# Block flips moved from TensorE to VectorE, and one transposition of key rows instead of two

### Which function is being tuned?

```python
def step(W, qkv):                      # the recurrence, over 4096 positions, for 2 sequences
    q_t, k_t, v_t = qkv
    y_t = jnp.einsum('bds,bs->bd', W, q_t)
    pred = jnp.einsum('bds,bs->bd', W, k_t)
    err = pred - v_t
    W = W - 0.01 * err[:, :, None] * k_t[:, None, :]
    return (W, y_t)

xn = _layernorm(x)                     # x is 2 x 4096 x 512, float32
h = _layernorm(xn) * gamma + beta
keys, values, queries = h @ Wk.T + bk, h @ Wv.T + bv, h @ Wq.T + bq   # 64, 512 and 64 wide
s = xn + ys                            # ys: the outputs of the recurrence
g = _silu(ffn(xn))                     # sigmoid(xr @ W_r.T) * (relu(xk @ W_k.T)**2 @ W_v.T)
out = x + s * g                        # xr, xk: mixes of xn with its row before
```

### What was edited?

In levels 1 to 5, whose blocks are at most 32 wide, `ypick[:, 1]` is flipped by VectorE's transpose, which turns each 32x32 block in place, instead of TensorE's; level 6 stays as it was. ScalarE then copies only the product, 128 columns, in these levels. The seed of `x_ps` is written to PSUM by VectorE directly, and the matmul with the identity that put it there is gone; one matmul by a zero state ahead of the loop opens the sum in that bank. The key rows of each chunk are transposed once, and ScalarE writes the version with exchanged halves with two copies of 64 partitions each.

```diff
@@ -68,6 +68,8 @@
     assert B == 2 and KQ == P
     NT = B * S // TT
     LEVELS = 6
+    FLIPS = 5
+    assert 2 ** FLIPS == 32
     assert 2 ** (LEVELS + 1) == C
 
     x_v = x.rearrange("b (n q) d -> b n q d", q=TT)
@@ -141,7 +143,6 @@
         qn = sb("qn", [P, J, 2 * DS], F32R)
 
         kqT = sb("kqT", [P, J, 4, C], F32R)
-        KQT_OUT = (slice(0, 3), slice(1, 4))
         KQT_Q = (0, 3)
         KQT_KQ = (slice(0, 2), slice(1, 4, 2))
         IS_K = (1, 0)
@@ -253,6 +254,7 @@
         at_lo = sem("at_lo")
         xT_mm = sem("xT_mm")
         turned = sem("turned")
+        flipped = sem("flipped")
         x_up = sem("x_up")
         t_hi = sem("t_hi")
         t_lo = sem("t_lo")
@@ -611,7 +613,10 @@
             def kqT_copy(t, j):
                 act.wait_ge(kqT_mm, t.nth(J, j + 1))
                 src = (b_ps, a_ps)[j]
-                copy(kqT[:, j, KQT_OUT[t.par]], src[:, 0:3 * C].rearrange("p (k q) -> p k q", k=3)).then_inc(kqT_ev, 1)
+                copy(kqT[:, j, KQT_KQ[t.par]], src[:, 0:2 * C].rearrange("p (k q) -> p k q", k=2))
+                keys = src[:, IS_K[t.par] * C:(IS_K[t.par] + 1) * C]
+                copy(kqT[0:DS, j, 2], keys[DS:2 * DS])
+                copy(kqT[DS:2 * DS, j, 2], keys[0:DS]).then_inc(kqT_ev, 1)
 
             def v_high(t, j):
                 act.wait_ge(v_ev, t.nth(J, j + 1))
@@ -623,7 +628,10 @@
 
             def turned_blocks(t, i):
                 act.wait_ge(xT_mm, t.nth(LEVELS, i))
-                copy(turn, a_ps[:, 0:2 * C].rearrange("p (k q) -> p k q", k=2)).then_inc(turned, 1)
+                if i <= FLIPS:
+                    copy(ox, a_ps[:, 0:C]).then_inc(turned, 1)
+                else:
+                    copy(turn, a_ps[:, 0:2 * C].rearrange("p (k q) -> p k q", k=2)).then_inc(turned, 1)
 
             def t_high(p):
                 act.wait_ge(t_done, p.nth(1, 1))
@@ -998,12 +1006,18 @@
                 dve.wait_ge(z_parts, t.nth(1, 1))
                 dve.wait_ge(seed_sum, t.nth(1, 1))
                 V.tensor_tensor(z_sum, ypick[:, 0], ypick[:, 1], ALU.add).then_inc(z_done, 1)
-                V.tensor_tensor(z[:, 0], z[:, 0], ident, ALU.add).then_inc(seeded, 1)
+                V.tensor_tensor(x_ps[:, 0:C], z[:, 0], ident, ALU.add).then_inc(seeded, 1)
                 dve.wait_ge(z_done, t.nth(1, 1))
                 V.tensor_tensor(z[:, 1], z_sum, couple[:, 1], ALU.mult).then_inc(z_begun, 1)
                 dve.wait_ge(seeded, t.nth(1, 1))
-                V.tensor_tensor(ypick, z[:, 0].unsqueeze(1).to_broadcast([P, 2, C]), pick[:, 0],
+                V.tensor_tensor(ypick, x_ps[:, 0:C].unsqueeze(1).to_broadcast([P, 2, C]), pick[:, 0],
                                 ALU.mult).then_inc(picked, 1)
+                flip(t, 1)
+
+            def flip(t, i):
+
+                dve.wait_ge(picked, t.nth(LEVELS, i))
+                V.transpose(lastT, ypick[:, 1]).then_inc(flipped, 1)
 
             def masked_rest(t):
 
@@ -1016,6 +1030,8 @@
                 dve.wait_ge(x_up, t.nth(LEVELS, i - 1))
                 V.tensor_tensor(ypick, x_ps[:, 0:C].unsqueeze(1).to_broadcast([P, 2, C]), pick[:, i - 1],
                                 ALU.mult).then_inc(picked, 1)
+                if i <= FLIPS:
+                    flip(t, i)
 
             def inverse_done(p):
 
@@ -1385,8 +1401,8 @@
                         pe.wait_ge(t_lo, t.nth(1, 0))
                 dst = (b_ps, a_ps)[j]
                 rows = ak[t.par][:, j].bitcast(F32)
-                sources = [rows[:, 4 * DS:6 * DS], rows[:, 6 * DS:8 * DS]]
-                sources.insert((0, 2)[t.par], qn[:, j].bitcast(F32))
+                sources = [rows[:, 4 * DS:6 * DS]]
+                sources.insert((0, 1)[t.par], qn[:, j].bitcast(F32))
                 for k, source in enumerate(sources):
                     last = nc.tensor.transpose(dst[:, k * C:(k + 1) * C], source, ident)
                 last.then_inc(kqT_mm, 1)
@@ -1407,15 +1423,18 @@
                 if i == 1:
                     pe.wait_ge(at_ev, t.nth(1, 1))
                     pe.wait_ge(z_begun, t.nth(1, 1))
-                    nc.tensor.matmul(x_ps[:, 0:C], ident, z[:, 0], start=True, stop=False, skip_group_check=True)
                 if i == 2:
                     pe.wait_ge(z_cut, t.nth(1, 1))
-                mm(a_ps[:, 0:C], z[:, i], ypick[:, 0], True, True)
-                nc.tensor.transpose(a_ps[:, C:2 * C], ypick[:, 1], ident).then_inc(xT_mm, 1)
+                last = mm(a_ps[:, 0:C], z[:, i], ypick[:, 0], True, True)
+                if i > FLIPS:
+                    last = nc.tensor.transpose(a_ps[:, C:2 * C], ypick[:, 1], ident)
+                last.then_inc(xT_mm, 1)
 
             def double_blocks(t, i):
 
                 pe.wait_ge(turned, t.nth(LEVELS, i))
+                if i <= FLIPS:
+                    pe.wait_ge(flipped, t.nth(FLIPS, i))
                 nc.tensor.matmul(x_ps[:, 0:C], lastT, ox, start=False, stop=False,
                                  skip_group_check=True).then_inc(x_up, 1)
 
@@ -1645,6 +1664,11 @@
                 kv_half(t, 1, 0)
                 kv_half(t, 1, 1)
 
+            def open_sum():
+
+                nc.tensor.matmul(x_ps[:, 0:C], s_hi[0][:, 0:P], s_hi[0][:, 0:C], start=True, stop=False,
+                                 skip_group_check=True)
+
             def zero_states(times):
                 for _ in range(times):
                     for i in range(2):
@@ -1652,6 +1676,7 @@
                                          skip_group_check=True)
 
             pe.wait_ge(dve_zero, 1)
+            open_sum()
             zero_states(7)
             for j in range(J):
                 xn_transposes(Tile(0, 0), j)
```

### What did one profiled run look like?

How to read it: one execution, slowest core, us unless ns; L and a number is a source line. 1 busy time by engine, 2 the same in 40 slices (tenths; PEclk the granted TensorE clock), 3 DMA queues, 4 the chain that set the end, 5 groups by cost and what they waited for, 6 DMA issues and landing times.

```text
span 1178.2 us, 21530 instructions
## 1 busy us (share of the span) xinstructions
PE 1161.1 (99%) x7000; PEld 1023.9 (87%) x7000; DVE 936.1 (79%) x1957; ACT 681.8 (58%) x1466; POOL 574.4 (49%) x629
## 2 busy tenths in 40 slices
PE   8799999999999999999999999999999999999998
PEld 6688888888888888888888888888888888888886
DVE  8778877778878788777788777788787887777874
ACT  7555556555566555556555665555655555665553
POOL 2644455545445444455354554454554445553534
PEclk9899999999999999999999999999999999999999
DMA  5111110111101111101111101111011111011100
GB/s 199 37 45 55 45 49 24 45 53 45 53 19 53 45 53 45 53 18 53 45 53 45 38 33 45 53 45 53 18 53 45 53 45 53 19 53 45 35 28 36
DMA packets 29797, 55.40 MB, mean 47 GB/s; under 512 B 2384, under 2 KB 3024, under 8 KB 29776
## 3 DMA queue, kind: packets, MB, share of 16 engines
q1 hardware_dynamic: 28800, 54.53, 12.8%
q10 hardware_dynamic: 976, 0.60, 0.2%
HBM read 38.35 MB, written 16.78 MB: 47 GB/s over the span
## 4 chain that ended last, share of the span: by engine, by line
PE 96%; DVE 3%; issue 0%; ACT 0%; POOL 0%; POOLq 0%; DVEq 0%
PE f_ps L1247 64%; PE y_ps L1247 8%; PE s_ps L1480 6%; PE a_ps L1247 5%; PE x_ps L1419 4%; PE f_ps L1281 2%; PE b_ps L1449 2%; PE a_ps L1414 2%; PE b_ps L1391 1%; PE a_ps L1391 1%; PE f_ps L1301 1%; DVE act L918 1%; PE x_ps L1410 1%; PE b_ps L1426 0%; DVE bn L878 0%
## 5 line engine op out<-in xcount | busy, mean ns | idle before, releaser
L424 POOL TENSOR_TENSOR v_lo<-v,v_hi 128x512 fp32r<-128x512 f32 x64 | 82.7, 1292 | 317.4 <-ACT v_hi L533 317.4
L1017 DVE TENSOR_TENSOR ypick<-x_ps,pick 128x256 f32<-128x256 f32 x160 | 68.0, 425 | 141.2 <-PE x_ps L1419 138.3
L533 ACT ACTIVATE turn<-a_ps 128x256 f32<-128x256 f32 x192 | 73.1, 381 | 134.5 <-PE a_ps L1414 134.5
L1247 PE MATMUL f_ps<-xkT_hi,wfk_lo 128*128 128x256 f32 x512 | 150.0, 293 | 0.0
L918 DVE SCALAR_TENSOR_TENSOR mix<-xt,rest_mu,mix 128x256 f32<-128x256 f32 x128 | 131.3, 1048 | 19.4 <-ACT mix L533 19.4
L1247 PE MATMUL f_ps<-xkT_lo,wfk_hi 128*128 128x256 f32 x512 | 144.6, 282 | 0.0
L1247 PE MATMUL f_ps<-xkT_hi,wfk_hi 128*128 128x256 f32 x512 | 144.6, 282 | 0.0
L445 POOL TENSOR_TENSOR o<-o,g 128x512 f32<-128x512 f32 x62 | 86.0, 1387 | 95.1 <-DVE o L1068 95.1
L439 POOL TENSOR_TENSOR actT_lo<-act,actT_hi 128x512 fp32r<-128x512 f32 x64 | 89.4, 1397 | 61.9 <-ACT actT_hi L666 60.7
L1247 PE MATMUL f_ps<-wr_hi,xrT_lo 128*128 128x512 f32 x256 | 112.7, 440 | 0.0
L1247 PE MATMUL f_ps<-wfv_hi,actT_lo 128*128 128x512 f32 x256 | 108.6, 424 | 0.1
(11 more groups left out here) (209 smaller groups left out, 3522.3 us busy)
## 6 DMA issues: line engine op xcount, KB each, us to landing
x_in<-x SPq DMA_DIRECT2D x32, 512.0 KB, 3.3
x_res<-x SPq DMA_DIRECT2D x32, 512.0 KB, 4.2
out<-o SPq DMA_DIRECT2D x64, 256.0 KB, 2.0
stage<-Wv_t SPq DMA_DIRECT2D x2, 512.0 KB, 7.4
g<-Wfk_t SPq DMA_DIRECT2D x2, 512.0 KB, 10.5
x_res<-Wfv_t SPq DMA_DIRECT2D x2, 512.0 KB, 13.3
gate_r<-Wr_t SPq DMA_DIRECT2D x1, 512.0 KB, 11.2
o<-Wr_t SPq DMA_DIRECT2D x1, 512.0 KB, 12.1
```

The costliest lines, as they stand in the source:

```text
L424: nc.gpsimd.tensor_tensor(v[t.par][1][:, j], v32, v[t.par][0][:, j].bitcast(F32), ALU.subtract).then_inc(v_lo, 1)
L533: return nc.scalar.activation(out_, in_, ACT.Copy, **kw)
L1017: V.tensor_tensor(ypick, x_ps[:, 0:C].unsqueeze(1).to_broadcast([P, 2, C]), pick[:, i - 1], ALU.mult).then_inc(picked, 1)
L1247: return nc.tensor.matmul(out_, lhsT, rhs, start=start, stop=stop)
```

### How fast was the old version?

| | value |
|---|---|
| median of 3 runs | 1180.07 us (1179.84 to 1180.1) |
| the profiled execution's time, its span | 1180.08 us, 1178.2 us |
| granted TensorE clock, mean | 0.995 |
| TensorE (PE) busy | 1161.1 us, 99% |
| VectorE (DVE) busy | 936.1 us, 79% |
| ScalarE (ACT) busy | 681.8 us, 58% |
| GpSimd (POOL) busy | 574.4 us, 49% |
| chain of waits that ended last | PE 96%, DVE 3% |
| VectorE idle ahead of `ypick`, line 1017, waiting for `x_ps` of TensorE | 138.3 us, 97 times |
| ScalarE idle ahead of `turn`, waiting for `a_ps` of TensorE | 134.5 us, 158 times |
| ScalarE copy `turn<-a_ps`, 128x256 | x192, mean 381 ns |
| ScalarE copy `kqT<-b_ps`, 128x384 | x32, mean 493 ns |
| ScalarE copy `inv_hi<-b_ps`, 128x128 | x32, mean 277 ns |
| TensorE's waits for VectorE's `ypick` | 5.7 us, 2 times |

### What happened to the run time?

Run time stayed within half a per cent, up by 0.37%.

The kernel became slightly slower: 1183.78 us (median of 7 runs, 1183.56 to 1184.76) against 1179.44 us in the same session. The ratio is 1.0037, with a 95% interval of 1.0026 to 1.0049. The prediction was 1169 us, faster.

The account below looks back on a forecast made before the run. TensorE was taken to bound the kernel: 0.99 us per tile removed, 31.7 us in all, would give 1148 us. With some 0.65 us given back, 0.34 us per tile (11 us) is kept: 1169 us, range 1154 to 1178 us.

Parts of the forecast that it names:

- TensorE bounds the kernel, and what it no longer issues is gained as long as the others deliver: Whole kernel: TensorE, busy 99% of the span, issues 0.99 us per tile less, 31.7 us in 32 tiles.
- A flip costs 0.33 us on VectorE's gapless run from the masks to the second pick, and TensorE then waits: Level 1: the first flip makes `qg` some 0.33 us later; TensorE, 0.55 us earlier, waits about 0.3 us there.
- the forecast's own slack: First level: the low half of `qg` ends at 608.18, 0.62 us before TensorE reads it at 608.80.
- ScalarE's additional key copies, some 0.5 us per tile, are made up by five shorter copies and land where there is slack: ScalarE: extra copies of key halves, some 0.5 us per tile, about made up by five shorter copies, landing in slack.
- TensorE waits 0.45 us in the first two levels: TensorE waits about 0.3 us for `qg` and about 0.15 us more at the second pick, behind the same chain.
- The fifth flip makes TensorE wait 0.25 us at the end of the tile: Gapless run ending with `g`: 0.17 us to spare, 0.33 us later, TensorE 0.11 us earlier; wait about 0.25 us.
- Some 0.65 us per tile is given back: Per tile: waits return some 0.65 of 0.99 us saved; 0.34 us is kept, 11 us in all.
- The three waits: TensorE's waits per tile: about 0.3 us for `qg`, 0.15 us at the second pick, 0.25 us for `g`.
- A range from 1154 to 1178 us: Kernel time, around 1169 us; chances 0.83 faster by over 0.2%, 0.07 within 0.2%, 0.10 slower.
- The way to the slower side that was named: A flip takes 1 us: both gapless VectorE runs grow 1.1 us, waits reach 2.2 us per tile, kernel near 1219 us.

### Why was the prediction wrong?

The kernel became 4.3 us slower (1183.78 against 1179.44 us) because the change lengthened the chain that TensorE waits for by 0.77 us per tile, where it had 0.24 us of slack. The chain runs, partly by data and partly by the order of each engine's instructions, from ScalarE's copies of the transposed keys over `bg_hi` and `bg_lo`, the masks, the first level's pick and `v` to VectorE's pick for the second level, called the second pick here; TensorE's product of the second level reads it. Alone, ScalarE's exchanged key copies delay that pick by 0.46 us, VectorE's first flip by 0.32 us. With only these two taken back and everything else of the change kept, the kernel takes 1159.28 us, 20.1 us below the kernel before. With only the keys taken back it takes 1169.51 us, so beside the flips the key part costs 14.3 us; with only the first flip taken back 1174.26 us, so beside the key part that flip costs 9.5 us.

The parts do not add up. In the kernel before, the key part alone costs 8.1 us (1187.50 us), and the flips with the seed alone gain 9.9 us; the sum would be a gain of 1.8 us, not a loss of 4.3 us. Per tile (35.82 us before, 36.04, 35.45 and 35.90 us) the difference is 0.23 us, about the slack: either part alone has it to use up, both together have it once.

Step by step:

- *TensorE bounds the kernel, and what it no longer issues is gained as long as the others deliver.* Right, including the condition. TensorE issues 0.99 us per tile less, as forecast: 0.44 us ahead of level 1, 0.22 us in levels 1 and 2, 0.33 us behind. All of it, and 0.08 us more, was spent waiting.
- *A flip costs 0.33 us on VectorE's gapless run from the masks to the second pick, and TensorE then waits.* Right. The flip's row is 312 ns, its effect on the second pick 0.32 us (from 11.05 to 11.37 us behind the first key transposition). With the key part undone TensorE waits 0.42 us per tile, more than the 0.23 us that the forecast's own slack would have left: it starts the transpositions of `xn` behind level 2 at 12.18 us after the tile's first key transposition, against 11.76 us if it never waited.
- *ScalarE's additional key copies, some 0.5 us per tile, are made up by five shorter copies and land where there is slack.* This is the step that failed, in size and in place. The copies of a tile take 1.93 us instead of 0.88, 1.05 us more. Rows of the kernel before would have come near it: 381 ns for a copy of 256 columns and twice 277 ns for one of 128, less the 493 ns of the copy that goes, are 0.44 us per chunk and 0.88 us per tile, an estimate. The five shorter copies save ScalarE time in the levels, behind the point where it is short. And the key copies stand ahead of `bg_hi` in ScalarE's order, `bg_hi` ahead of `bg_lo`, and `bg_lo` ahead of the masks on VectorE: `bg_lo` starts 0.87 us later (3.13 against 2.26 us behind the first key transposition). VectorE's idle time absorbs about half, the masks start 0.40 us later, and the second pick 0.45 us, as one addition (`z<-turn`), which GpSimd's `v_lo` now overlaps, takes 0.34 instead of 0.28 us. The products that read the copies had slack indeed; that was the consumer that had been looked at, and the wrong one.
- *TensorE waits 0.45 us in the first two levels.* With the copies on the same chain it was 1.08 us (the `xn` transpositions behind level 2 start 12.62 us after the first key transposition, and 11.54 us if TensorE never waited), more than the 0.99 us saved. The wait is the delay of the chain (0.77 us) plus TensorE's earlier arrival (0.55 us) less the slack (0.24 us). The forecast had 0.33 and 0.55 us and so counted on 0.43 us of slack: 0.44 us of its error are the copies, about 0.19 us the slack.
- *The fifth flip makes TensorE wait 0.25 us at the end of the tile.* No such wait: `g` ended 0.17 us ahead of its reader before and after, and what lies behind level 2 kept the whole saving of its three transpositions (23.28 against 23.62 us). The run on VectorE was gapless, but not all of it was work: the flip was absorbed by an instruction that stood blocked anyway (last section).
- *Some 0.65 us per tile is given back.* The three waits as they are named, 0.3, 0.15 and 0.25 us, add up to 0.70 us; the 0.05 us is rounding, 1.6 us in the kernel's time, and has no part in the miss.
- *A range from 1154 to 1178 us.* It held no case in which ScalarE's copies reach TensorE. The way to the slower side that was named, a flip of 1 us, had the right form (a longer gapless run) and the wrong link.

The Trainium skill, page "VectorE: DVE Perf Modes", section "The three transpose paths", gives 311 ns for a VectorE transpose of 128x128 in bf16. The trace's 312 ns, here in fp32, agrees.

What stays open: why three copies take 0.98 us where they exchange partition halves and 0.84 us where they do not. Either the exchange itself is slow, or it matters that these copies read columns which the copy ahead of them has just read; no run tells the two apart.

### What carries over to other kernels?

Time saved on the bounding engine ahead of a point where it will wait is worth nothing: find the chain that ends at each wait, measure its slack against the arrival after the saving, and add up everything that the change puts on that chain. For work moved to another engine, the consumers of its results are only half of what to look at; the next instruction in that engine's order, and whom that one feeds, is the other half. Here keeping four of five flips and leaving the first and the keys alone turned a loss of 4.3 us into a gain of 20.1 us.

### What did the runs show of the hardware?

A ScalarE copy from PSUM has a large fixed part: 128 partitions x 384 columns took 493 ns, 256 columns 386 ns, 128 columns 277 ns. That is some 0.11 us per 128 columns and some 0.17 us for the instruction, an estimate from these three. Half the partitions saved nothing: 64 partitions x 128 columns took 272 ns. So three instructions instead of one, for four blocks of 128 columns instead of three, doubled the time.

VectorE stood blocked while GpSimd worked. Before, VectorE:

```profile
623.99 2.33 DVE L918 SCALAR_TENSOR_TENSOR mix<-xt,rest_mu,mix 128x256 f32<-128x256 f32 x1
```

Beside it, GpSimd before:

```profile
623.82 2.21 POOL L412 TENSOR_TENSOR xnT_lo<-xt,xnT_hi 128x1024 fp32r<-128x1024 f32 x1 [2.72 <-ACT xnT_hi L533]
```

VectorE after:

```profile
626.04 0.65 DVE L842 TENSOR_TENSOR s_lo<-s_ps,s_hi 128x512 fp32r<-128x512 f32 x1
626.61 1.89 DVE L926 SCALAR_TENSOR_TENSOR mix<-xt,rest_mu,mix 128x256 f32<-128x256 f32 x1
```

GpSimd after:

```profile
626.01 2.21 POOL L414 TENSOR_TENSOR xnT_lo<-xt,xnT_hi 128x1024 fp32r<-128x1024 f32 x1 [2.60 <-ACT xnT_hi L535]
```

The chain to the second pick holds two such blocks. VectorE on it, before:

```profile
608.21 1.95 DVE L1011 TENSOR_TENSOR z<-z_sum,couple 128x640 f32<-128x640 f32 x1
610.09 1.82 DVE L834 TENSOR_TENSOR xrT_lo<-act,xrT_hi 128x512 fp32r<-128x512 f32 x2
```

Beside it, GpSimd before:

```profile
608.20 1.28 POOL L424 TENSOR_TENSOR v_lo<-v,v_hi 128x512 fp32r<-128x512 f32 x1 [3.11 <-ACT v_hi L533]
609.44 1.32 POOL L430 TENSOR_TENSOR ak<-kq,ak 128x256 fp32r<-128x256 f32 x1
```

`z<-z_sum,couple` ends 0.68 us behind `v_lo`; its shortest run in this kernel, with no GpSimd instruction beside it, was 0.82 us. The first of the two `xrT_lo` takes 1.22 us and ends 0.55 us behind `ak`, the second takes 0.68 us. So some 1.1 and 0.5 us of the chain are blocks, an estimate from these rows, several times the slack of 0.24 us. What the kernel would gain without them was not tried.

What matters is what sets the end of a block. The fifth flip stands in front of one whose GpSimd instruction waits for ScalarE's `xnT_hi`, so the flip does not move its end: the block became 0.44 us shorter (1.89 instead of 2.33 us), and the flip cost nothing. The first flip stands ahead of a block too, but there GpSimd's `v_lo` waits for `v_hi`, and that for VectorE's own `v`: what delays `v` by 0.35 us delays the block's end with it, and that of the next one, as GpSimd's `ak` follows `v_lo` at once. The other three flips lie where VectorE waits for TensorE anyway.
